# Two-layer gated attention block with routed experts: GpSimd's row statistics and the expert weights' splits in another order

## The chip, the cores and the metric

The kernel runs on one core of a Trainium2 chip. The metric is the device time of one execution in microseconds (us). Engines are named as the profile names them: PE is TensorE (PEld its weight loads), DVE is VectorE, ACT is ScalarE, POOL is GpSimd, SP issues DMAs.

## The reference

16 sequences of 512 rows with 512 columns pass through two layers. The change lies in the first half of the first layer and in what prepares its routing:

```python
x = x + tanh(g_xattn[0]) * attention0(layernorm(x), ctx)      # 16 heads of 32, 120 keys a sequence
x = x + tanh(g_ffn[0])   * routed_ffn(layernorm(x))           # 8 experts
x = x + tanh(g_xattn[1]) * attention1(layernorm(x), ctx)
x = x + tanh(g_ffn[1])   * ternary_linear(layernorm(x))

# routed_ffn: the expert of a row is argmax(softmax(x @ Wg + bg)) % 8,
# the row's result relu(x @ We[e] + be[e]) times the winning probability
# layernorm: (x - mean) / sqrt(var + 1e-5), over the 512 columns
```

## The kernel before

Everything is in float32; a product of matrices is made in three passes over a high and a low part (hi, lo) of each operand, lines 120 to 122. ScalarE copies the high part, VectorE subtracts it from the whole to get the low part.

The program has stages: `prepare` (up to about 210 us), `attend_and_route` (the first attention and the choice of experts, to about 1008 us), `run_experts` (to about 1255 us), `attend_context` and `quantized_layer`. The change is in `attend_and_route`. There, each engine has one instruction stream for all batches, written as a function `iteration(b, odd, s, r, route, attend, prefetch)`. A batch is one sequence in four tiles of 128 rows. Iteration b does the attention of batch b (`attend`), the gate and the choice of experts for batch b - 1 (`route`), and loads and projects batch b + 1 (`prefetch`). Batches 0 to 2 are straight code, batches 3 to 14 run in a loop (`Fori`) of six turns of two batches, batch 15 (`attend` and `route`, no `prefetch`) and the iteration 16 (`route` alone) are straight code again. I call the pass of one batch through the loop a turn, so it has twelve. Inside the loop a wait whose value depends on the batch is made against a register (`wait_apart`, line 57 and after).

The order of work is written out by hand, engine by engine, and an engine takes its instructions in that order. The parts that matter:

- TensorE ends an iteration with the four output projections (`back`, into `attend_sums`, one for each tile). The next iteration begins with the scores of head group 1, then it transposes tiles 0 and 1 of the normalized rows of the batch before (`turn_routed`, line 784; in the profile the source is called attend_xn), then comes `query` 2, `weigh` 0, `gate` 0, the transposes of tile 2, and so on. In iteration 16 nothing stands between the last `back` and those transposes.
- VectorE takes each output projection from PSUM and adds it to the rows (`add_up`, line 1161); that also gives the sum of each row. Between the tiles it places the rows of the batch before (`place_rows`, `chances`). In batch 15 it also makes two splits of expert weights (`expert_lo`, line 1166: 128 x 2048, raw weights minus their high part, both in SBUF), of experts 0 and 3.
- GpSimd makes of a tile's row sum the mean (`mean_routed`, line 1314), ScalarE sums the squares (`square_of`, line 969), and GpSimd makes the scale and the normalized rows (`normalize_routed`, lines 1320, 1323, 1325 and, 512 wide, 1328).
- ScalarE in batch 15: squares of tiles 0 and 1, high parts of the weights of experts 0 and 3 (`expert_hi`, line 963), square of tile 2, high part of expert 7. Iteration 16 begins on ScalarE with the high part of the transposed rows (`routed_hi`, line 927), whose low part VectorE makes (`routed_lo`, line 1048); then come the square of tile 3 and the high part of expert 5.
- In iteration 16 VectorE takes the four gate sums (`gate_logits`, line 1099) and searches the winner of each row (`gate_best`: lines 1105 and 1107). Then `choose` (the one-hot product, line 1118), the ranks from TensorE, the place of each row, the plan of the experts' slots, and the remaining four splits. GpSimd's own part in it is two splits (line 1341) and the scatter of the rows (line 1336).

## Time and profile before

| | us |
|---|---|
| median of 3 timed runs | 1540.11 (1538.57 to 1540.85) |
| the profiled execution | 1542.0, span 1540.2 |
| granted clock of TensorE, mean | 0.959 of full speed |
| PE, DVE, ACT, POOL busy | 1418.4, 1059.5, 776.3, 673.7 |
| one turn of the loop | 46 |

A row of the timeline is: start in us from the span's start, duration, engine, line, operation, output<-inputs, how many instructions of that kind are merged in it; in brackets the idle time of the engine just before and what ended it. An engine's instructions overlap a little: the next may start before the one ahead has fully ended.

### The profile page before, as it was taken

The page shows a single profiled execution, that of the slowest core. Times are in us where ns is not written, and L with a number is a line of the kernel's source. Part 1 is how long each engine was busy: PE and PEld are TensorE (multiplying, and loading weights), DVE is VectorE, ACT ScalarE, POOL GpSimd, SP SyncE. Part 2 cuts the span into 40 slices and gives each one's busy share as a digit, 9 for nine tenths or more (in the row PEclk, how much of TensorE's full clock was granted, in tenths as well). Part 3 has the DMA queues.
Part 4 walks back from the last instruction along what each step waited for, and adds up shares of the span by engine and source line. Part 5 has one row for each costly group of instructions (what it writes and reads, how often), then busy time and mean ns, then how long its engine had stood idle before and what let it go on. Part 6 is the DMA issues. An engine that isn't in the chain of part 4 may idle for free. (4 is left out here: it accounts for less than half of the span.)

```text
span 1540.2 us, 26313 instructions
## 1 busy us (share of the span) xinstructions
PE 1418.4 (92%) x7479; PEld 1045.0 (68%) x7490; DVE 1059.5 (69%) x2166; ACT 776.3 (50%) x1711; POOL 673.7 (44%) x1063
## 2 busy tenths in 40 slices
PE   7999978999999999999999998469999956999598
PEld 6888855777777777777777775358877744766365
DVE  5586745666667666677666675658878852899698
ACT  3321124555556555556555554535555532777554
POOL 0022232454343554333454332626666653554486
PEclk9999988999999999999999998779999987999799
DMA  6889860112111212111212104558777747664055
GB/s 204 237 281 306 277 197 20 46 70 75 52 41 64 74 67 74 58 45 51 74 67 74 66 14 137 203 162 238 233 232 236 229 144 233 209 193 113 35 205 205
DMA packets 105732, 213.40 MB, mean 139 GB/s; under 512 B 9728, under 2 KB 24064, under 8 KB 105664
## 3 DMA queue, kind: packets, MB, share of 16 engines
q1 hardware_dynamic: 94864, 176.96, 37.0%
q0 software_dynamic: 10800, 35.60, 5.9%
q8 instruction: 34, 0.56, 0.1%
q14 instruction: 34, 0.28, 0.1%
HBM read 132.34 MB, written 80.19 MB: 138 GB/s over the span
## 5 line engine op out<-in xcount | busy, mean ns | idle before, releaser
L945 ACT ACTIVATE attend_weights<-attend_score,attend_shift 120x512 f32<-120x512 f32 x256 | 172.8, 693 | 68.9 <-DVE attend_shift L1076 68.9
L1314 POOL TENSOR_SCALAR attend_minus_mean<-attend_row_sum 128x1 f32<-128x1 f32 x64 | 16.2, 253 | 340.4 <-DVE attend_x L1161 340.3
L1076 DVE TENSOR_REDUCE attend_shift<-attend_score 120x4 f32<-120x2048 f32 x64 | 146.0, 2282 | 2.9 <-PE attend_score L821 2.9
L1048 DVE TENSOR_TENSOR attend_x_t_lo<-attend_turns,attend_x_t_hi 128x512 fp32r<-128x512 f32 x128 | 86.7, 687 | 74.2 <-ACT attend_x_t_hi L927 74.2
L927 ACT ACTIVATE attend_x_t_hi<-attend_turns 128x512 fp32r<-128x512 f32 x128 | 74.7, 600 | 97.6 <-PE attend_turns L784 97.5
L120 PE MATMUL experts_sums<-expert_w,experts_x_t_lo 128*128 x284 | 119.3, 420 | 0.3 <-DVE experts_x_t_lo L1469 0.3
L122 PE MATMUL experts_sums<-expert_w,experts_x_t_hi 128*128 x284 | 112.7, 397 | 0.0
L121 PE MATMUL experts_sums<-expert_w,experts_x_t_hi 128*128 x284 | 112.6, 397 | 0.0
L120 PE MATMUL attend_sums<-wo_hi,attend_out_t_lo 128*128 128x512 f32 x256 | 103.9, 406 | 5.5 <-DVE attend_out_t_lo L1069 5.2
L120 PE MATMUL attend_sums<-attend_x_t_hi,wq_lo 128*128 128x512 f32 x256 | 106.6, 417 | 1.4 <-DVE attend_x_t_lo L1048 1.4
L120 PE MATMUL attend_sums<-wg_hi,attend_x_t_lo 128*128 128x512 f32 x256 | 106.3, 415 | 0.8 <-DVE attend_x_t_lo L1048 0.8
L1429 POOL DMA_INDIRECT results<-experts_x,experts_to x71 | 80.4, 1132 | 56.4 <-DVE experts_moments L1480 31.9
L121 PE MATMUL attend_sums<-wg_lo,attend_x_t_hi 128*128 128x512 f32 x256 | 101.7, 397 | 0.0
L122 PE MATMUL attend_sums<-wg_hi,attend_x_t_hi 128*128 128x512 f32 x256 | 101.6, 397 | 0.0
L122 PE MATMUL attend_sums<-attend_x_t_hi,wq_hi 128*128 128x512 f32 x256 | 101.6, 397 | 0.0
L121 PE MATMUL attend_sums<-attend_x_t_lo,wq_hi 128*128 128x512 f32 x256 | 101.5, 396 | 0.0
L122 PE MATMUL attend_sums<-wo_hi,attend_out_t_hi 128*128 128x512 f32 x256 | 100.8, 394 | 0.0
L121 PE MATMUL attend_sums<-wo_lo,attend_out_t_hi 128*128 128x512 f32 x256 | 100.7, 393 | 0.0
L1161 DVE SCALAR_TENSOR_TENSOR attend_x<-attend_sums,gates,attend_x 128x512 f32<-128x512 f32 x64 | 48.0, 750 | 72.3 <-PE attend_sums L122 71.7
L1525 ACT ACTIVATE experts_inner<-experts_inner 128x512 f32<-128x512 f32 x71 | 44.9, 632 | 99.1 <-DVE experts_inner L1491 99.1
L784 PEld LDWEIGHTS attend_turns<-ident,attend_xn 128*128 128x128 f32 x512 | 61.0, 144 | 40.7 <-issue 14.8
L784 PE MATMUL attend_turns<-ident,attend_xn 128*128 128x128 f32 x512 | 76.0, 283 | 12.7 <-POOL attend_xn L1328 5.3
(281 smaller groups left out, 3936.7 us busy)
## 6 DMA issues: line engine op xcount, KB each, us to landing
experts_x<-routed SPq DMA_DIRECT2D x71, 258.0 KB, 3.6
experts_bias<-in_L_ffn_be SPq DMA_DIRECT2D x71, 256.0 KB, 4.1
x<-results SPq DMA_DIRECT2D x16, 1028.0 KB, 7.7
attend_x<-in_x SPq DMA_DIRECT2D x16, 1024.0 KB, 5.6
out_x<-x SPq DMA_DIRECT2D x32, 512.0 KB, 2.8
raw<-in_x SPq DMA_DIRECT2D x8, 1024.0 KB, 8.4
prepare_raw<-in_x SPq DMA_DIRECT2D x8, 1024.0 KB, 8.5
expert_raw<-in_L_ffn_We SPq DMA_DIRECT2D x8, 1024.0 KB, 7.5
```

Of the source, the lines that this page charges most:

```text
L120: pe.matmul(out, left_lo, right_hi, start=first, stop=False)
L121: pe.matmul(out, left_hi, right_lo, start=False, stop=False)
L122: return pe.matmul(out, left_hi, right_hi, start=False, stop=last)
L784: last = pe.transpose(turns[:, bank, c, :], source[:, c * P:(c + 1) * P], consts["ident"][:])
L927: act.activation(out, turns[:, bank], ACT.Copy).then_inc(S[done], 1)
L945: act.activation(weights[0:KEYS, m % 2, g, :], score[0:KEYS, g, :], ACT.Exp, bias=shift[0:KEYS, m % 2, g:g + 1], accum_out=total[0:KEYS, m ...
L1048: dve.tensor_tensor(lo, turns[:, bank], hi.bitcast(F32), ALU.subtract).then_inc(S["turn_done"], 1)
L1076: dve.tensor_reduce(shift[0:KEYS, m % 2, :], score[0:KEYS], AX_X, ALU.max, negate=True).then_inc(S["shifted"], 1)
L1161: dve.scalar_tensor_tensor(x1[:, odd, i, 0:D], sums[:, bank, :], consts["gates"][:, 0:1], x[odd][:, i, :], ALU.mult, ALU.add, accum_out=ro ...
L1314: pool.tensor_scalar(minus_mean1[:, i:i + 1], row_sum1[:, i:i + 1], -1.0 / D, None, ALU.mult).then_inc(S["mean1_made"], 1)
L1429: pool.indirect_dma_start(t["results"], bass.IndirectOffsetOnAxis(ap=to[:, k:k + 1], axis=0), x[k][:, 0:RESULT], None).then_inc(stored[k], 16)
L1525: act.activation(inner[k % 2][:], inner[k % 2][:], ACT.Relu).then_inc(clipped, 1)
```

## The change

Three edits, all in the hand-written orders of `attend_and_route`. GpSimd, in every batch: mean and normalizing of tile 0, then of tile 1, 2, 3; before, the mean of tile i + 1 was taken ahead of normalizing tile i. Batch 15: ScalarE makes the high part of expert 0 between the squares of tiles 0 and 1, that of expert 3 stays behind the square of tile 1; VectorE makes the split of expert 0 behind adding tile 2 instead of ahead of it, and that of expert 3 behind tile 3. Iteration 16: VectorE searches the winners of tile 2 before it takes the gate sums of tile 3 instead of after.

```diff
@@ ScalarE
                 if attend:
                     square_of(b, odd, 0)
+                if attend and not prefetch:
+                    expert_hi(HI[0])
+                if attend:
                     square_of(b, odd, 1)
                 if attend and not prefetch:
-                    expert_hi(HI[0])
                     expert_hi(HI[1])
@@ VectorE
+                if route and not attend:
+                    gate_best(p, 2, logits_at[2])
                 if route:
                     logits_at[3] = gate_logits(s, p, 3)
+                if route and attend:
                     gate_best(p, 2, logits_at[2])
+                if route:
                     gate_best(p, 3, logits_at[3])
...
+                if attend:
+                    add_up(s, b, odd, 2)
                 if attend and not prefetch:
                     expert_lo(DVE_LO[0])
                 if attend:
-                    add_up(s, b, odd, 2)
+                    add_up(s, b, odd, 3)
                 if attend and not prefetch:
                     expert_lo(DVE_LO[1])
-                if attend:
-                    add_up(s, b, odd, 3)
@@ GpSimd
                 if attend:
-                    mean_routed(s, b, 0)
                     for i in range(TILES):
-                        if i + 1 < TILES:
-                            mean_routed(s, b, i + 1)
+                        mean_routed(s, b, i)
                         normalize_routed(b, odd, i)
```

## Rows read from the trace of the kernel before

**Rows 1.** The page, busy time of each engine over the span.
```profile
PE 1418.4 (92%) x7479; PEld 1045.0 (68%) x7490; DVE 1059.5 (69%) x2166; ACT 776.3 (50%) x1711; POOL 673.7 (44%) x1063
```
**Rows 2.** Waits of TensorE's matmuls, 400 to 946 us: total, times, longest.
```profile
PE attend_sums L120 <- DVE attend_out_t_lo L1069: 2.2, 10, 0.3
```
**Rows 3.** Timeline of TensorE in a turn, 551 to 556 us.
```profile
551.03 1.09 PE L784 MATMUL attend_turns<-ident,attend_xn 128*128 128x128 f32 x8
551.88 0.48 PE L120 MATMUL attend_sums<-attend_x_t_hi,wq_lo 128*128 128x512 f32 x1
...
554.78 1.06 PE L830 MATMUL attend_turns<-attend_weights,attend_v_shared 120*32 120x512 f32 x8
```
**Rows 4.** Timeline of GpSimd in the same turn: mean 1, normalizing tile 0, mean 2.
```profile
545.75 0.21 POOL L1314 TENSOR_SCALAR attend_minus_mean<-attend_row_sum 128x1 f32<-128x1 f32 x1 [2.51 <-DVE attend_x L1161]
546.42 0.19 POOL L1320 TENSOR_SCALAR attend_spread<-attend_square_sum 128x1 f32<-128x1 f32 x1 [0.45 <-ACT attend_square L969]
...
547.75 0.78 POOL L1328 TENSOR_SCALAR attend_xn<-attend_x 128x512 f32<-128x512 f32 x1 [0.22 <-POOL attend_x L1325]
548.49 0.22 POOL L1314 TENSOR_SCALAR attend_minus_mean<-attend_row_sum 128x1 f32<-128x1 f32 x1
```
**Rows 5.** Timeline of ScalarE there: squares of tiles 0 and 2, first high part.
```profile
545.41 0.73 ACT L969 ACTIVATE attend_square<-attend_x,attend_minus_mean 128x512 f32<-128x512 f32 x1
...
548.85 0.73 ACT L969 ACTIVATE attend_square<-attend_x,attend_minus_mean 128x512 f32<-128x512 f32 x1 [1.92 <-POOL attend_minus_mean L1314]
...
551.72 0.60 ACT L927 ACTIVATE attend_x_t_hi<-attend_turns 128x512 fp32r<-128x512 f32 x1 [2.05 <-PE attend_turns L784]
```
**Rows 6.** Timeline of VectorE in the last batch: adding tile 1, both splits.
```profile
959.20 0.75 DVE L1161 SCALAR_TENSOR_TENSOR attend_x<-attend_sums,gates,attend_x 128x512 f32<-128x512 f32 x1 [2.29 <-PE attend_sums L122]
...
962.94 2.29 DVE L1166 TENSOR_TENSOR expert_w<-expert_raw,expert_w 128x2048 fp32r<-128x2048 f32 x1 [1.78 <-ACT expert_w L963]
...
965.82 2.29 DVE L1166 TENSOR_TENSOR expert_w<-expert_raw,expert_w 128x2048 fp32r<-128x2048 f32 x1
```
**Rows 7.** Timeline of GpSimd there: mean 2, normalizing tile 1, two splits.
```profile
965.99 2.20 POOL L1314 TENSOR_SCALAR attend_minus_mean<-attend_row_sum 128x1 f32<-128x1 f32 x1 [3.63 <-DVE attend_x L1161]
...
969.50 0.77 POOL L1328 TENSOR_SCALAR attend_xn<-attend_x 128x512 f32<-128x512 f32 x1
...
979.94 9.15 POOL L1341 TENSOR_TENSOR expert_w<-expert_raw,expert_w 128x2048 fp32r<-128x2048 f32 x2
```
**Rows 8.** Timeline of ScalarE there: square 0, two high parts, routed_hi, square 3.
```profile
957.26 0.72 ACT L969 ACTIVATE attend_square<-attend_x,attend_minus_mean 128x512 f32<-128x512 f32 x1 [6.72 <-POOL attend_minus_mean L1314]
...
961.01 3.70 ACT L963 ACTIVATE expert_w<-expert_raw 128x2048 fp32r<-128x2048 f32 x2
...
970.74 0.58 ACT L927 ACTIVATE attend_x_t_hi<-attend_turns 128x512 fp32r<-128x512 f32 x1
...
971.98 0.71 ACT L969 ACTIVATE attend_square<-attend_x,attend_minus_mean 128x512 f32<-128x512 f32 x1
```
**Rows 9.** Timeline of TensorE there: transposes of tiles 0 and 1, first gate matmul.
```profile
964.44 0.60 PE L784 MATMUL attend_turns<-ident,attend_xn 128*128 128x128 f32 x4
970.33 1.12 PE L784 MATMUL attend_turns<-ident,attend_xn 128*128 128x128 f32 x4 [5.29 <-POOL attend_xn L1328]
972.10 0.79 PE L120 MATMUL attend_sums<-wg_hi,attend_x_t_lo 128*128 128x512 f32 x1 [0.65 <-DVE attend_x_t_lo L1048]
```
**Rows 10.** One group's durations (min/median/max, ns), and timelines at 285 us.
```profile
L1086 DVE TENSOR_TENSOR attend_v_shared<-attend_v,attend_share x64: 291/293/623, 231.8 to 946.8; 120x128 f32<-120x128 f32 x64
...
284.04 2.31 POOL L1303 TENSOR_SCALAR attend_xn<-attend_x,attend_scales 128x512 f32<-128x512 f32 x3
...
285.09 0.62 DVE L1086 TENSOR_TENSOR attend_v_shared<-attend_v,attend_share 120x128 f32<-120x128 f32 x1
```
**Rows 11.** Timeline of VectorE at the end of routing: a search, the one-hot product.
```profile
988.51 0.69 DVE L1107 FIND_INDEX8 attend_best_at<-attend_best,attend_logits 128x8 uint32<-128x512 f32 x1
...
989.63 0.19 DVE L1118 TENSOR_TENSOR attend_one_hot<-numbers,attend_expert 128x32 bf16<-128x32 f32 x1
```

## The prediction

> **What bounds the kernel now.** The page first: TensorE is busy 92% of the span, VectorE 69%, ScalarE 50%, GpSimd 44% [rows 1]. So an edit on GpSimd, ScalarE or VectorE is worth what TensorE stops waiting for, or what it starts waiting for. The second view is the waits of TensorE over the twelve turns of the loop: its matmuls wait for one thing alone, ten times, 2.2 us in all [rows 2]. In the loop TensorE never waits for GpSimd and has almost nothing to win; an edit there can only be free or cost. The third view is the timeline around the point where TensorE takes GpSimd's product, the normalized rows (xn1, line 1328) of tiles 0 and 1 of the batch just finished, in the loop [rows 3 to 5] and in the last batch [rows 6 to 9]. In the last batch TensorE stands 5.29 us for tile 1 of xn1 [rows 9]. There is something to win there.
>
> **Part 1, GpSimd's order in the loop.** Before, GpSimd takes mean 1 ahead of normalizing tile 0; after, tile 0 is finished first. No instruction is added or removed. Look at who is late. Mean 1 runs at 545.75. The normalizing of tile 0 starts at 546.42, since its square starts on ScalarE only at 545.41, behind other work [rows 4, 5]. It holds GpSimd until 548.49, where the next mean starts (2.07 us from 546.42) [rows 4]. The new mean 1 takes the place that mean 2 has now, 548.49, 2.74 us later than 545.75. Behind it come, each step by a row of the same batch: the square of tile 1 starts where that of tile 2 does now, 548.85 [rows 5]; square to normalizing is 1.01 us (545.41 to 546.42) [rows 4, 5]; normalizing 2.07 us, and its last instruction is over 0.04 us later (547.75 and 0.78 against 548.49) [rows 4]. So xn1 of tile 1 is there at 548.85 + 1.01 + 2.07 + 0.04 = 551.97, and TensorE starts some 0.06 us behind, 552.03 (as 970.33 behind 969.50 + 0.77 in the last batch [rows 7, 9]). Now TensorE transposes tiles 0 and 1 without a gap: eight transposes from 551.03, the next matmul at 551.88, so tile 1 starts half way, at 551.46 [rows 3]. The new wait is 0.57 us, and the restart costs nothing that I can read. TensorE works in order and what stands behind the transposes (the query projection, weighing, gates) is bound by it, so the wait is paid in full.
>
> Who else is behind it: ScalarE now has the square of tile 2 ahead of the first copy of the transposed rows (line 927, 551.72 [rows 5]). Mean 2 comes at 551.93, its square at 552.3 to 553.1, so that copy moves to 553.1 and VectorE's low half to about 553.7 to 554.4. TensorE needs this for the weighing at 554.78 + 0.57; 0.9 us is left. VectorE's search of score maxima, 2.3 us behind it, ends at 556.7; ScalarE comes to its result at about 557.8. Nothing more is late, and VectorE's later waits end with TensorE's sums. If that cover were gone, up to 0.9 us a turn would come on top.
>
> The loop has twelve turns: 12 x 0.57 = 6.8 us. The three batches ahead of it are straight code, where a relay is shorter (the 0.22 us that GpSimd idles ahead of 547.75 is a wait against a register [rows 4], and two more hand-overs have one): nothing to 0.57 us each. I take 0.2 us in all, nearer to nothing, as the three register waits come to about as much as the wait itself. **Sum of part 1: +7.0 us** (bounds, for hand-overs 0.1 us shorter or longer: 5.4, with nothing for the three batches, and 8.4).
>
> **Part 2, the last batch.** Now VectorE's first split of expert weights waits until 962.94 for ScalarE's two weight copies (961.01, 3.70 us), and the sum of tile 2 stands behind it; mean 2 therefore starts at 965.99 [rows 6 to 8], and by the old order nothing of tile 1 is normalized until then. After the change, with times of before: the square of tile 0 (957.26) is followed at once by normalizing, 957.26 + 1.01 + 2.07 = 960.3, less 0.2 since the register wait is not in straight code [rows 4, 8]; mean 1 at 960.1, its square 960.4, normalizing from 961.3, and its 512-wide instruction at 961.3 + 1.2 = 962.5. VectorE: tile 1 is added at 959.20 and a tile takes TensorE 2.7 us (two from 959.20 to 964.44, when it turns to its transposes, and 0.2 us, estimated, until the last sum is out [rows 6, 9]), so tile 2 is added at 961.9, and the first split starts with the end of that (0.75 us, the next a little before its end), at 962.6; its copy on ScalarE, half of the 3.70 us, is done at 960.1. The two meet within 0.1 us, and this matters: mean 2, normally 0.2 us, took 2.20 us beside a split of 2.29 us that had started 0.17 us before it [rows 6, 7], and the other way round VectorE's product of two SBUF tiles took 0.62 us at 285.09, median 0.293, while GpSimd was in its normalizing [rows 10]. The later one waits for the earlier. (The Trainium skill, SBUF — State Buffer, section Who interferes with whom, says that such a VectorE instruction and a GpSimd one that reads SBUF take a shared read port in turn and that the first to start keeps it. By that rule the gain below is 1 to 2 us, and 4.3 us without it; the two rows agree with it.)
>
> If GpSimd is first (I take this, 962.5 against 962.6): xn1 of tile 1 at 963.3, and TensorE's 5.29 us of waiting are gone. The split runs 963.3 to 965.5, mean 2 follows at 965.6, its square to 966.5, ScalarE's third weight copy 1.85 us, and the first copy of transposed rows starts at 968.4 instead of 970.74 [rows 8]: the gate matmul starts at 969.7 instead of 972.10 [rows 9], 2.4 us earlier. Most of the 5.29 us has turned into a wait for ScalarE. TensorE idles long all the same, so I leave the slow clock as it is (the first gate matmul 0.79 us against 0.48 [rows 3, 9]). If the split is first, mean 2 falls behind the second split as it does now, and the gate starts 0.3 us earlier.
>
> Third tile's search ahead: one search with its small instructions (0.7 us, the row is 0.69 [rows 11]) leaves the path between the last gate sum and the routing; it fits in VectorE's idle time before that sum. 0.7 us gained. But behind it the one-hot product (989.63, two SBUF inputs) [rows 11] comes near GpSimd's own two splits, which end at 979.94 + 9.15 = 989.09 [rows 7]. Their start follows tile 3, whose square starts at 971.98 now [rows 8] and at 970.6 then (tile 2's normalizing waits for the second split until 968.4 and ends at 970.4, mean 3 behind it), 1.4 us earlier: an end at 987.7. If the one-hot product has to wait for them, the gain is 989.63 - 987.7 = 1.9, not 2.4 + 0.7 = 3.1. I take 2.0 (bounds: 1.0, the split first; 4.3, no blocking anywhere, 3.6 + 0.7, the gate then at 968.5 behind the second split). The rest up to the experts follows the placing of rows and moves as one.
>
> **The sum.** 7.0 - 2.0 = +5.0 us. The profiled execution took 1542.0 us (span 1540.2); the three timed runs have 1540.11 as median. On the median: **1545.1 us**. A measurement of this kernel can tell about 0.2%, 3.1 us, from no change.
>
> **The rivals.** (1) The last batch gives all: no blocking between VectorE and GpSimd that counts, 4.3 us, and the loop costs 7.0: +2.7, 1542.8, no measurable change. For it: the meeting point is only estimated to 0.1 us. Against: the 2.20 us of mean 2. With the loop at its low bound of 5.4 it is +1.1. (2) Faster: the loop takes the 0.57 us out of a later wait of TensorE and pays nothing. Its place is the wait for the low half of the attention output (0.3 us, ten times) [rows 2]. It decides where that wait hangs on something that started before the transposes. Then the change is -4.3 us at best, 1535.8, and -2.0, 1538.1, with blocking. Against it: that wait is for TensorE's own weighing of the same turn, which moves with it. (3) The cover of 0.9 us in the loop is gone: VectorE's low half reaches the weighing too late. 0.3 us a turn more is +3.6, 1548.7. For it: three engines hand over in 2.4 us; against: each step is from a row. (4) The order in the code moves nothing because GpSimd is not late: excluded by mean 1 at 545.75 against 548.49.
>
> **How the numbers follow.** Forecast (with either engine first in the last batch) 0.68: 1542.5 to 1547.5, nearly all above 1543.2. Rival 1: 0.13, within 0.2%. Rival 2: 0.10, of which 0.06 faster by over 0.2%. Rival 3: 0.09, slower. Slower: 0.64 of the forecast and 0.09: 0.73. Within: 0.04 + 0.13 + 0.04 = 0.21. Faster 0.06. The range leaves out rival 2 and the far end of rival 3: 1541.5 to 1548.8.
>
> **What would show it.** In the loop, TensorE's transposes (L784) wait for GpSimd (xn, L1328) 0.5 to 0.6 us in each of twelve turns, mean 1 starts some 2.7 us later against the sums, and a turn is 0.57 us longer than now. In the last batch the wait of 5.29 us is gone and one of about 4 us stands in front of the first gate matmul, released by VectorE's low half; one of the normalizing instruction of tile 1 and the first split is longer than 0.8 or 2.3 us. One search stands between the last two gate sums. The prediction is wrong if the loop's turn keeps its length, or if the first gate matmul of the last batch comes over 3.6 us earlier against the end of the last back projection.

## The result, and the profile after

The changed kernel takes 1545.95 us (median of 20 runs, 1542.19 to 1553.5) against 1541.05 us of the kernel before on the same chip (20 runs): ratio 1.0039, 95% interval 1.0027 to 1.0051. It is slower, by more than the 0.2% that a measurement can tell. The forecast was 1545.1. The profiled execution has a span of 1544.2 us against 1540.2.

The page, busy time of each engine ([rows 1] of before):

```profile
PE 1420.2 (92%) x7489; PEld 1044.7 (68%) x7490; DVE 1059.4 (69%) x2166; ACT 777.1 (50%) x1711; POOL 673.2 (44%) x1063
```

No engine has more work. Waits of TensorE's matmuls in the loop, 400 to 952 us (total, times, longest; [rows 2]):

```profile
PE attend_turns L784 <- POOL attend_xn L1334: 4.8, 12, 0.4
PE attend_sums L120 <- DVE attend_out_t_lo L1071: 2.4, 11, 0.3
```

The first row is new: twelve waits for GpSimd, one a turn. The wait for the low half is what it was, 0.2 us each time. Timelines of the turn that [rows 3 to 5] show (from here on a row has start, duration, engine, line, operation, output <- input, and in brackets the idle time before it with its releaser); first TensorE, then GpSimd, then ScalarE:

```profile
553.79 0.66 PE L784 MATMUL attend_turns<-ident,attend_xn 128*128 128x128 f32 x4
554.85 0.65 PE L784 MATMUL attend_turns<-ident,attend_xn 128*128 128x128 f32 x4 [0.41 <-POOL attend_xn L1334]
555.26 0.48 PE L120 MATMUL attend_sums<-attend_x_t_hi,wq_lo 128*128 128x512 f32 x1
```
```profile
545.78 0.23 POOL L1320 TENSOR_SCALAR attend_minus_mean<-attend_row_sum 128x1 f32<-128x1 f32 x1 [16.72 <-DVE attend_x L1163]
549.18 0.19 POOL L1326 TENSOR_SCALAR attend_spread<-attend_square_sum 128x1 f32<-128x1 f32 x1 [3.17 <-ACT attend_square L969]
...
550.51 0.77 POOL L1334 TENSOR_SCALAR attend_xn<-attend_x 128x512 f32<-128x512 f32 x1 [0.22 <-POOL attend_x L1331]
551.25 0.22 POOL L1320 TENSOR_SCALAR attend_minus_mean<-attend_row_sum 128x1 f32<-128x1 f32 x1
552.62 0.19 POOL L1326 TENSOR_SCALAR attend_spread<-attend_square_sum 128x1 f32<-128x1 f32 x1 [1.14 <-ACT attend_square L969]
...
553.95 0.77 POOL L1334 TENSOR_SCALAR attend_xn<-attend_x 128x512 f32<-128x512 f32 x1 [0.22 <-POOL attend_x L1331]
```
```profile
548.17 0.73 ACT L969 ACTIVATE attend_square<-attend_x,attend_minus_mean 128x512 f32<-128x512 f32 x1
...
551.61 0.72 ACT L969 ACTIVATE attend_square<-attend_x,attend_minus_mean 128x512 f32<-128x512 f32 x1 [2.62 <-POOL attend_minus_mean L1320]
...
555.05 0.72 ACT L969 ACTIVATE attend_square<-attend_x,attend_minus_mean 128x512 f32<-128x512 f32 x1 [2.62 <-POOL attend_minus_mean L1320]
...
555.77 0.58 ACT L927 ACTIVATE attend_x_t_hi<-attend_turns 128x512 fp32r<-128x512 f32 x1
```

Mean 1 (551.25) now stands behind the normalizing of tile 0, and the squares of tiles 1 and 2 wait 2.62 us for their means. Tile 1 is ready at 554.72 instead of in time, and the four transposes of tile 0 are followed by a gap. From the start of the last transpose of tile 0 to the first of tile 1 it is 0.11 us in each of the twelve turns of before and 0.68 us (once 0.69, once 0.62) here: 0.57 us more. From one batch's first sum to the next it is 45.94 us before and 46.62 us after (mean of ten), 0.68 more.

The last batch, after ([rows 6 to 9] of before). VectorE, GpSimd, ScalarE, TensorE:

```profile
970.12 0.75 DVE L1163 SCALAR_TENSOR_TENSOR attend_x<-attend_sums,gates,attend_x 128x512 f32<-128x512 f32 x1 [0.79 <-PE attend_sums L122]
...
970.80 2.31 DVE L1168 TENSOR_TENSOR expert_w<-expert_raw,expert_w 128x2048 fp32r<-128x2048 f32 x1
973.03 0.74 DVE L1163 SCALAR_TENSOR_TENSOR attend_x<-attend_sums,gates,attend_x 128x512 f32<-128x512 f32 x1
...
973.70 2.28 DVE L1168 TENSOR_TENSOR expert_w<-expert_raw,expert_w 128x2048 fp32r<-128x2048 f32 x1
976.93 0.69 DVE L1050 TENSOR_TENSOR attend_x_t_lo<-attend_turns,attend_x_t_hi 128x512 fp32r<-128x512 f32 x1 [0.95 <-ACT attend_x_t_hi L927]
```
```profile
970.71 2.87 POOL L1334 TENSOR_SCALAR attend_xn<-attend_x 128x512 f32<-128x512 f32 x1
973.55 0.22 POOL L1320 TENSOR_SCALAR attend_minus_mean<-attend_row_sum 128x1 f32<-128x1 f32 x1
...
986.01 9.14 POOL L1347 TENSOR_TENSOR expert_w<-expert_raw,expert_w 128x2048 fp32r<-128x2048 f32 x2
```
```profile
973.80 0.72 ACT L969 ACTIVATE attend_square<-attend_x,attend_minus_mean 128x512 f32<-128x512 f32 x1 [2.60 <-POOL attend_minus_mean L1320]
...
974.52 1.89 ACT L963 ACTIVATE expert_w<-expert_raw 128x2048 fp32r<-128x2048 f32 x1
976.33 1.06 ACT L927 ACTIVATE attend_x_t_hi<-attend_turns 128x512 fp32r<-128x512 f32 x2
```
```profile
972.64 0.60 PE L784 MATMUL attend_turns<-ident,attend_xn 128*128 128x128 f32 x4
973.64 0.66 PE L784 MATMUL attend_turns<-ident,attend_xn 128*128 128x128 f32 x4 [0.40 <-POOL attend_xn L1334]
977.68 0.80 PE L120 MATMUL attend_sums<-wg_hi,attend_x_t_lo 128*128 128x512 f32 x1 [3.39 <-DVE attend_x_t_lo L1050]
```

Here the reader sees the wait of 5.29 us, forecast to be gone, shrunk to 0.40, and 3.39 us in front of the first gate matmul in its place. GpSimd's 512-wide instruction took 2.87 us instead of 0.77, beside a split that started 0.09 us **after** it.

The end of the routing, VectorE ([rows 11]), a search and what follows:

```profile
993.93 0.68 DVE L1109 FIND_INDEX8 attend_best_at<-attend_best,attend_logits 128x8 uint32<-128x512 f32 x1
994.65 0.54 DVE L1115 TENSOR_SCALAR attend_expert_u<-attend_best_at 128x4 uint32<-128x4 uint32 x1
...
995.43 0.19 DVE L1120 TENSOR_TENSOR attend_one_hot<-numbers,attend_expert 128x32 bf16<-128x32 f32 x1
```

L1115, the first instruction of the choice of experts, took 0.54 us; GpSimd's two splits end at 986.01 + 9.14 = 995.15, just ahead of it.

**Where the time went**, by the two profiled executions. Measured from the batches' first sums and the first instruction of the next stage (GpSimd's IOTA, at 1008.50 before and 1014.55 after): ahead of batch 0 +0.46; batches 0 to 2 +0.31; from batch 3 to batch 15 +7.43; last batch and routing -2.15 (52.35 to 50.20 us); the stages behind -2.04. Together +4.0. The +7.43 are 12 x 0.68 = 8.2 less about 0.7: a stretch at the lower clock (granted clock 0.50, 1.2 GHz) begins in an idle time of TensorE of 4.91 us in batch 15, the same in both, and lies at 945.78 to 956.02 in the one and 953.17 to 963.41 in the other. Work starts again at 947.25 and 956.10, so that before has 8.8 us of the slow stretch left for its work and after 7.3. The windows of the two kernels show it (window, length, PE busy, PEld, DVE, ACT, POOL, with counts, granted clock, DMA share, GB/s), before first:

```profile
947.25:956.02 8.77, 7.34 (x22) 4.12 (x23) 1.58 (x5) 1.30 (x3) 0.00 (x0) 0.50 0.40 121
```
```profile
956.10:963.41 7.31, 5.88 (x17) 3.33 (x18) 1.58 (x5) 1.30 (x3) 0.00 (x0) 0.50 0.31 105
```

### The profile page after: what moved, and what is told of

Its sections match the earlier page's. It is cut to its first block and busy times, and to the rows that moved or that the text cites. A ratio compares the mean times of both kernels' runs of the same rounds, so it can differ in the third digit from the quotient of the medians.

```text
span 1544.2 us, 26323 instructions
## 1 busy us (share of the span) xinstructions
PE 1420.2 (92%) x7489; PEld 1044.7 (68%) x7490; DVE 1059.4 (69%) x2166; ACT 777.1 (50%) x1711; POOL 673.2 (44%) x1063
```

## The experiments

Ratios are to the kernel before, timed side by side on the same chip, with 95% intervals. The diffs are excerpts. e2, e3 and e4 are edits of the kernel after, e1, e5 and e7 of the kernel before; e6, e8 and e9 are edits of e2, e10 of e9, and e11 and e12 of e10. "Against the transposes" means: time behind the start of TensorE's last transposes of tile 0 in the last batch (964.44 in [rows 9], 972.64 above). On that scale:

| kernel | turn, us | gap in the turn | tile 1 | first gate | last gate sum | one-hot | next stage |
|---|---|---|---|---|---|---|---|
| before | 45.94 | 0.11 | 5.89 | 7.65 | 22.59 | 25.19 | 44.06 |
| after | 46.62 | 0.68 | 1.00 | 5.04 | 20.42 | 22.79 | 41.91 |
| e1 | 46.59 | 0.70 | 0.43 | 7.76 | 22.88 | 25.48 | 43.80 |
| e2 | 45.93 | 0.11 | 0.97 | 5.01 | 19.52 | 22.76 | 41.49 |
| e3 | 46.05 | 0.12 | 0.43 | 4.88 | 19.38 | 23.20 | 41.98 |
| e4 | 46.99 | 1.24 | 1.42 | 7.49 | 22.46 | 24.46 | 42.84 |
| e5 | 45.91 | 0.11-0.17 | 5.86 | 7.65 | 22.34 | 24.93 | 43.33 |
| e6 | 45.93 | 0.11 | 0.97 | 5.01 | 19.51 | 22.76 | 41.53 |
| e7 | 45.93 | 0.11 | 5.87 | 7.65 | 22.29 | 24.90 | 43.29 |
| e8 | 45.94 | 0.11 | 1.05 | 5.10 | 19.61 | 21.61 | 40.13 |
| e9 | 45.93 | 0.11 | 0.97 | 3.21 | 19.54 | 21.54 | 40.11 |
| e10 | 45.94 | 0.11 | 0.98 | 3.22 | 15.70 | 19.08 | 37.94 |
| e11 | 45.94 | 0.11 | 0.98 | 3.22 | 15.73 | 17.89 | 41.91 |
| e12 | 45.81 | 0.11 | 1.01 | 3.26 | 17.11 | 19.16 | 38.95 |

The columns of the gate hold a part that is not order: a stretch at the lower clock lies around the first gate matmuls, and not at the same place in each profiled execution. It covers 4.4 us from the first gate matmul on before (969.68 to 976.50), 6.2 us after (977.06 to 983.89) and 3.4 us in e2 (968.60 to 972.01); in e10 there is none up to the last gate sum.

### e1: GpSimd's order alone

```diff
                 if attend:
-                    mean_routed(s, b, 0)
                     for i in range(TILES):
-                        if i + 1 < TILES:
-                            mean_routed(s, b, i + 1)
+                        mean_routed(s, b, i)
                         normalize_routed(b, odd, i)
```

> The kernel before with one edit: GpSimd takes mean and normalizing tile by tile, in every batch. My theory (the new order makes TensorE wait for GpSimd in each of the twelve turns of the loop, and the last batch's other two edits give about 2 us back): a turn is 46.6 us instead of 45.93, the batches 0 to 2 cost 0.2 to 0.3 us, the last batch gains nothing (the first gate matmul starts 7.5 to 7.8 us behind the transposes of tile 0, as before), so the whole is 8 us slower, ratio 1.005. Rival (what costs lies in the last batch's edits, or in ScalarE's and VectorE's changed code, not in GpSimd's order): a turn stays at 45.93 us, ratio 1.000.

Measured: 1545.89 us, ratio 1.0062 (1.0039 to 1.0086). The turn is 46.59 us, with the wait for GpSimd twelve times, 5.0 us. Without the new order of VectorE and ScalarE the last batch wins nothing at the first gate (7.76 against 7.65), although tile 1 is there early (0.43). So this order alone makes the whole loss.

### e2: the new order in the last batch alone

```diff
                 if attend:
-                    for i in range(TILES):
-                        mean_routed(s, b, i)
-                        normalize_routed(b, odd, i)
+                    if not prefetch:
+                        for i in range(TILES):
+                            mean_routed(s, b, i)
+                            normalize_routed(b, odd, i)
+                    else:
+                        mean_routed(s, b, 0)
+                        for i in range(TILES):
+                            if i + 1 < TILES:
+                                mean_routed(s, b, i + 1)
+                            normalize_routed(b, odd, i)
```

> The kernel after, but GpSimd keeps the old order in batches 0 to 14 and takes the new one in batch 15 alone. My theory: the loop's turn is 45.93 us again, TensorE never waits for GpSimd in it, and the last batch keeps its 2 us: ratio 0.9987, 2 us faster than before and 8 us faster than the kernel after. Rival (the loop's cost comes with the straight code of the last batch): ratio as of the kernel after, 1.003 to 1.004.

Measured: 1536.78 us, ratio 0.9995 (0.998 to 1.001). The turn is back at 45.93 us, and the next stage starts 2.57 us earlier against the transposes. In time this gain of 2.6 us (0.17%) cannot be told from nothing; it is the traces that show it.

### e3: the stall taken away at its start

```diff
+                if attend and prefetch:
+                    square_of(b, odd, 0)
                 if route:
                     gate_mass(p, 3)
-                if attend:
+                if attend and not prefetch:
                     square_of(b, odd, 0)
```

> The kernel after with one edit on ScalarE: in batches 0 to 14 the square of tile 0 is taken ahead of the gate's fourth exponential (gate_mass 3, 0.7 us) instead of behind it. My theory (the relay that TensorE waits for starts with this square, which comes late because ScalarE is busy): it starts 0.7 us earlier, the normalized rows of tile 1 are there 0.7 us earlier, more than the 0.57 us that TensorE waits, so the wait in the loop is gone and a turn is 45.9 to 46.0 us: ratio 0.9987. Rival (the relay is held by VectorE's sums or GpSimd's own queue, or the turn is longer because VectorE's work moved): a turn stays at 46.6 us, ratio 1.004.

Measured: 1538.87 us, ratio 1.0003 (0.9987 to 1.002), where 0.9987 was expected. The twelve waits are gone (gap 0.11 to 0.13) with GpSimd's order kept. The cause of the stall is therefore the late square of tile 0, with all that now queues behind it. The turn is still 0.11 us longer than before; that rest has no wait of its own in the trace (0.07 us of it are there when the weighing starts), and what it is stays open. The kernel also gave a second look at the meeting in the last batch, with GpSimd further ahead (its 512-wide instruction, then VectorE's first split):

```profile
964.95 0.77 POOL L1336 TENSOR_SCALAR attend_xn<-attend_x 128x512 f32<-128x512 f32 x1
965.69 2.26 POOL L1322 TENSOR_SCALAR attend_minus_mean<-attend_row_sum 128x1 f32<-128x1 f32 x1
```
```profile
965.12 2.73 DVE L1170 TENSOR_TENSOR expert_w<-expert_raw,expert_w 128x2048 fp32r<-128x2048 f32 x1
```

GpSimd started 0.17 us ahead and kept its 0.77; the split took 2.73 instead of 2.29, and mean 2 then waited for it (2.26).

### e4 and e5: one power more in both orders

```diff
                 pool.wait_ge(S["spread1_made"], n)
+                if i == 0:
+                    pool.tensor_tensor(extra[:], spread1[:, i:i + 1], half[:, 0:1], ALU.pow)
```

> The kernel after, with GpSimd taking the power of tile 0 (one column, 0.57 us and 0.08 us around it) a second time into a spare column, in every batch. My theory: the relay is in the path in full, so a turn grows by the whole 0.65 us, from 46.62 to about 47.3 us, and TensorE's wait from 0.57 to 1.2 us. Rival (part of the wait is slack that something else sets): a turn grows by clearly less, or not at all.

> The kernel before with one extra power (0.57 us, into a column nobody reads) in GpSimd's normalizing of tile 0 of each batch, the same dose that the changed kernel had. Theory: in the old order tile 1 is normalized with about 0.5 us to spare, so the dose of 0.57 us (0.65 us with its gap) is nearly swallowed: the wait ahead of the transposes of tile 1 stays below 0.25 us and the turn between 45.93 and 46.1 us. Rival: the old order has no slack either, TensorE is paced by GpSimd in both, and the turn grows by 0.4 us or more, as it did in the changed kernel (0.37).

The power is written to a new column in SBUF, `extra`, declared ahead of the normalized rows; no other experiment but e12 has it.

Measured: on the changed kernel (e4) one run of 1551.45 us; the gap grows from 0.68 to 1.24 us, nearly the whole dose, and the turn from 46.62 to 46.99, 0.37 us. On the kernel before (e5) one run of 1539.9; the gap stays at 0.11 to 0.17, and the turn at 45.91. TensorE's waits for GpSimd, 410 to 945 us, in e4:

```profile
PE attend_turns L785 <- POOL attend_xn L1337: 11.4, 12, 1.0
```

So the old order had at least 0.5 us to spare, and the new one none. That the turn of e4 grows by less than its gap does not show that a wait is given back. In e4, e5 and e12, the three kernels with the column `extra`, the matmuls of the gates are shorter than in all others, stall or no stall; here before, then e5 (min/median/max in ns):

```profile
L121 PE MATMUL attend_sums<-wg_lo,attend_x_t_hi x192: 390/394/397, 418.3 to 939.8; 128*128 128x512 f32 x192
L121 PE MATMUL attend_sums<-wg_lo,attend_x_t_hi x189: 387/389/398, 420.6 to 939.6; 128*128 128x512 f32 x189
```

e12, which has no stall and no dose, turns in 45.81 us where before takes 45.94, 0.13 less. Against a turn shortened by that, e4's grows by 0.50 of the 0.56 us, so the wait is paid nearly in full, as the prediction had it. That the place of the tiles in SBUF does this was not tried apart.

e4 shows one thing more, in the last batch: its first gate matmul comes at 7.49, hardly earlier than before (7.65), though GpSimd's and VectorE's orders are those of the kernel after. GpSimd comes later there by the dose, and the first split starts ahead of it (GpSimd, then VectorE's first split):

```profile
975.71 2.21 POOL L1334 TENSOR_TENSOR attend_x<-attend_minus_mean,attend_x 128x1 f32<-128x1 f32 x1
...
978.76 2.25 POOL L1321 TENSOR_SCALAR attend_minus_mean<-attend_row_sum 128x1 f32<-128x1 f32 x1
```
```profile
975.58 2.29 DVE L1169 TENSOR_TENSOR expert_w<-expert_raw,expert_w 128x2048 fp32r<-128x2048 f32 x1
```

The split holds GpSimd 2.0 us ahead of its 512-wide instruction, mean 2 starts at 978.76, behind the start of the second split (978.45), and waits for that too: the prediction's case of the split first, at its price. So of the last batch's gain at the gate, 2.6 us, nearly all hangs on GpSimd having no more than its 512-wide instruction of tile 1 left when the first split starts.

### e6 and e7: the search ahead

```diff
-                if route and not attend:
-                    gate_best(p, 2, logits_at[2])
                 if route:
                     logits_at[3] = gate_logits(s, p, 3)
-                if route and attend:
                     gate_best(p, 2, logits_at[2])
-                if route:
                     gate_best(p, 3, logits_at[3])
```

e6 is e2 with this edit; e7 is the kernel before with the edit the other way round.

> The kernel with the new order in the last batch alone, but with the third tile's search put back behind the last gate sum. Theory: the expert choice (the instruction two ahead of the one-hot product) waits for the end of GpSimd's own two splits anyway, which in that kernel lie 22.5 us behind the last transposes of tile 0; so the 0.7 us of the search is idle time of VectorE wherever it stands, the one-hot product stays at 22.8 us (within 0.15) and the next stage starts as before within 0.15 us. Rival: the search is on the path, and both come about 0.5 to 0.7 us later.

> The kernel before with nothing but the third tile's search ahead of the last gate sum. Theory: the last gate sum comes at 22.6 us behind the transposes of tile 0, the splits of GpSimd end at about 24.65; the one-hot product at 25.19 has at most 0.1 to 0.4 us to win before it stands at the end of the splits: the next stage starts 0 to 0.4 us earlier. Rival: the whole search is gained, 0.7 us. In time nothing that can be measured either way.

Measured: e6 (one run, 1535.32 us) has the one-hot product at 22.76, as e2 has it; e7 (one run, 1539.76 us) 2.61 us behind its last gate sum, as before has it (2.60). The first instruction of the choice in e2, then in e6, timelines of VectorE:

```profile
984.46 1.42 DVE L1115 TENSOR_SCALAR attend_expert_u<-attend_best_at 128x4 uint32<-128x4 uint32 x1
```
```profile
986.18 0.82 DVE L1115 TENSOR_SCALAR attend_expert_u<-attend_best_at 128x4 uint32<-128x4 uint32 x1
```

With the search ahead it comes 0.6 us earlier and takes 0.6 us longer (1.42 against 0.82 us). The search was worth nothing in e2 and in the kernel before. In the kernel after, whose last gate sum comes 0.9 us later than e2's, L1115 waited only 0.37 us of its 0.54, so that by these rows the search is worth an estimated 0.2 us there.

### e8: GpSimd with one split

(VectorE's row of splits at the end starts one later, so that it stays four.)

```diff
-        DVE_LO, POOL_LO = (0, 3, 4, 1, 6, 2), (7, 5)
+        DVE_LO, POOL_LO = (0, 3, 7, 4, 1, 6, 2), (5,)
...
                 if route:
                     routed_lo(r, p, 1)
+                if not attend:
+                    expert_lo(DVE_LO[2])
```

> The kernel with the new order in the last batch alone, and there the split of expert 7 (4.6 us on GpSimd, 2.3 us on VectorE) moved from GpSimd to VectorE's idle time ahead of the third low half. Theory (VectorE's choice waits for GpSimd's own splits): with one split on GpSimd, its end is 4.6 us earlier, nothing holds the choice, and the one-hot product starts some 2.1 us behind the last gate sum instead of 3.2: the next stage starts 1 to 1.3 us earlier than in that kernel, ratio to the kernel before 0.9985 to 0.9995. Rival (the choice is late by its own chain, the placing is bound elsewhere): no change, ratio as in that kernel; or later, if the split on VectorE holds up the low halves.

Measured: 1534.92 us, ratio 0.9984 (0.9969 to 0.9998). GpSimd's split, then VectorE's choice:

```profile
977.46 4.64 POOL L1349 TENSOR_TENSOR expert_w<-expert_raw,expert_w 128x2048 fp32r<-128x2048 f32 x1
```
```profile
983.89 0.17 DVE L1115 TENSOR_SCALAR attend_expert_u<-attend_best_at 128x4 uint32<-128x4 uint32 x1
```

With the split over at 982.10 the choice takes 0.17 us, and the one-hot product comes 2.00 us behind the last gate sum instead of 3.24. That VectorE's choice waits for GpSimd's splits is thereby shown. In e9 too, with the split over at 985.51, it takes 0.17 us, and in the seven kernels where it starts 0.19 us or more before the split's end it ends some 0.04 us behind that end. The next stage starts 1.36 us earlier than in e2.

### e9: transposed copies ahead of the weights' copies

```diff
                 if route:
                     routed_hi(r, 1)
+                if not attend:
+                    expert_hi(HI[2])
...
                 if route:
                     routed_lo(r, p, 1)
+                if not attend:
+                    expert_lo(DVE_LO[1])
+                    expert_lo(DVE_LO[2])
```

(with `expert_hi(HI[2])` and `expert_lo(DVE_LO[1])` taken out of iteration 15, and the lists of e8).

> The kernel with the new order in the last batch alone, and there the third high weight copy of ScalarE moved behind the copies of the transposed rows, and the splits that VectorE has ahead of the low halves (experts 3 and 7, the latter from GpSimd) behind the second low half. Theory: ahead of the first gate matmul TensorE waits for ScalarE's transposed copy, which stands behind the third weight copy of 1.9 us; without it the first gate matmul comes 3.35 us behind the transposes of tile 0 instead of 5.0, the one-hot product at 19.8 instead of 22.8 us, and the next stage 3 us earlier than in that kernel: some 5.5 us ahead of the kernel before, ratio 0.9955 to 0.998. Rival: the weight work that is moved comes back later, where experts or gate sums wait for it, and less than 1.5 us of it is gained.

Measured: 1535.17 us, ratio 0.9976 (0.9961 to 0.9992). The first gate matmul comes at 3.21, as forecast (1.8 us earlier), but the last gate sum at 19.54, where e2 has it. GpSimd, mean 3 and spread 3:

```profile
969.58 2.25 POOL L1322 TENSOR_SCALAR attend_minus_mean<-attend_row_sum 128x1 f32<-128x1 f32 x1
972.76 1.24 POOL L1328 TENSOR_SCALAR attend_spread<-attend_square_sum 128x1 f32<-128x1 f32 x1 [0.93 <-ACT attend_square L969]
```

The two VectorE splits, 969.26 to 973.95, hold both, and tile 3 is late. TensorE is also at the lower clock from 977.60 to 981.01, in tile 3's gate. The rival was right: the work came back in another place.

### e10: one split behind the low half

```diff
                 if not attend:
                     expert_lo(DVE_LO[1])
-                    expert_lo(DVE_LO[2])
...
                 if route:
                     square_of(p, 1 - odd, 3)
+                if route and not attend:
+                    routed_hi(r, 2)
                 if not attend:
                     expert_hi(HI[3])
```

(`routed_hi(r, 2)` is left out at its old place in iteration 16, and the row of splits at the end is five.)

> The kernel with the transposes ahead of the third weight copy won 1.8 us at the first gate matmul and lost it at the third gate sum: two VectorE splits one behind the other held GpSimd's mean 3 for 2.25 us and its spread 3 for 1.24 us. Here one split (expert 3) stays behind the second low half, that of expert 7 goes to the row of splits at the end, and ScalarE's third transposed copy goes ahead of the fourth weight copy and the first exponential. Theory (the splits' hold on GpSimd is what cost it): mean 3 is still held by one split, but tile 3 is normalized 2 us earlier; the gate sums 3 and 4 come 2 to 4 us earlier against the transposes of tile 0 (16.75 and 19.54 us there), and the one-hot product is then held by GpSimd's one split, near 19.5 us; the next stage starts 1.5 to 2.5 us earlier than in that kernel, ratio to the kernel before 0.995 to 0.9975. Rival: the gate sums are bound elsewhere, and less than 0.7 us comes of it.

Measured: 1534.91 us, ratio 0.9969 (0.9954 to 0.9984): faster than both kernels. The last gate sum comes at 15.70 (forecast 2 to 4 us earlier, it is 3.8), the next stage 2.2 us earlier than in e9. Not all of the 3.8 us is order: e9 has a stretch at the lower clock in its gate, e10 none, and e12, with e10's order up to the last gate sum and such a stretch (963.96 to 967.37), has it at 17.11, 1.4 us later than e10. The one-hot product is not touched by that (19.08 and 19.16), as it is held by something else. What stands in the way now is again the choice behind GpSimd's split:

```profile
978.63 4.55 POOL L1351 TENSOR_TENSOR expert_w<-expert_raw,expert_w 128x2048 fp32r<-128x2048 f32 x1
```
```profile
981.66 1.56 DVE L1119 TENSOR_SCALAR attend_expert_u<-attend_best_at 128x4 uint32<-128x4 uint32 x1
```

The split ends at 983.18, and L1119 takes 1.56 us, to 983.22.

### e11: GpSimd's split ahead of the scatters

```diff
-                else:
+                if attend and not prefetch:
                     for e in POOL_LO:
                         expert_lo(e)
```

> The same kernel, with GpSimd's one split (expert 5, 4.6 us) ahead of the four row scatters of the batch before (5 us) instead of behind them. Theory (VectorE's choice waits for the end of that split): the split then ends some 5 us earlier, at about 15 us behind the transposes of tile 0, before the choice is due, and the one-hot product starts 2.0 us behind the last gate sum, some 1 to 2 us earlier than in that kernel. Rival: the scatters, now 4.6 us later, hold up the scatters of the last batch, or the split blocks VectorE's small instructions between the gate sums, and nothing or less than nothing comes of it.

Measured: 1537.49 us, ratio 0.9984 (0.9968 to 1.0). The one-hot product does come 1.2 us earlier (17.89), but then VectorE stands:

```profile
983.99 0.19 DVE L1143 TENSOR_REDUCE attend_rank_sum<-attend_rank_own 128x4 f32<-128x32 f32 x1
989.56 0.16 DVE L1146 SCALAR_TENSOR_TENSOR attend_place<-attend_expert,attend_rank_sum 128x4 uint32<-128x4 f32 x1 [5.38 <-DMA routed<-attend_x,attend_place]
```

`place` (L1146) is written only when the scatters of the batch before are done (a wait on `scattered` stands ahead of it), and their fourth instruction comes at 18.2 instead of 13.3 us. The 5.4 us of waiting (984.18 to 989.56) took the gain and 4 us more. This is the rival's case; its step is the placing of the rows, ahead of the scatters.

### e12: VectorE's last splits behind the last scatter

```diff
             iterations(pool, iteration)
+            pool.memset(extra[:], 0.0).then_inc(S["issued"], 1)
...
+            dve.wait_ge(S["issued"], 1)
             for e in DVE_LO[2:]:
                 expert_lo(e)
```

> The kernel with one split behind the second low half, and VectorE's five last splits now start only when GpSimd has issued the fourth scatter of the last batch. In the kernel before, in the changed one and in all others the fourth scatter's instruction takes 3.04 us on GpSimd where the others take 0.97, and VectorE's row of splits starts just ahead of it. Theory (a split on VectorE holds up GpSimd's scatter instruction too): the fourth takes about 1 us, and the next stage, which starts 9.2 us behind it, starts some 2 us earlier against the one-hot product (18.9 us there, 16.9 here); the splits end 1 us later and are not needed before: ratio to the kernel before 0.995 to 0.997. Rival: the next stage waits for the eight writes of the pad rows on SyncE's queue (9.9 us from issue to end), not for the fourth scatter, and gains nothing, or the fourth scatter takes 3 us for another reason.

Measured: 1532.82 us (5 runs), ratio 0.9953 (0.9939 to 0.9967). GpSimd's fourth scatter in e10 and then in e12, then VectorE's splits in e12:

```profile
990.03 3.04 POOL L1346 DMA_INDIRECT routed<-attend_x,attend_place  x1 [0.30 <-issue]
1002.31 0.19 POOL L1427 IOTA experts_pad_row<- 128x71 int32 x1 [9.24 <-POOLq L54]
```
```profile
985.49 0.96 POOL L1348 DMA_INDIRECT routed<-attend_x,attend_place  x1 [0.30 <-issue]
...
998.70 0.19 POOL L1430 IOTA experts_pad_row<- 128x71 int32 x1 [12.13 <-POOLq L54]
```
```profile
986.60 11.10 DVE L1173 TENSOR_TENSOR expert_w<-expert_raw,expert_w 128x2048 fp32r<-128x2048 f32 x5 [1.10 <-POOL attend_extra L1380]
```

The fourth scatter takes 0.96 us instead of 3.04: VectorE's split held it up. But the next stage starts 19.79 us behind the one-hot product, not 16.9 as forecast; in e10 it was 18.86. It starts 12.25 us behind the end of the fourth scatter, where all others have 8.7 to 9.5 us, so something else ended last in e12: most likely the last split, whose end (997.70) is 1.0 us ahead of it, and to start the splits 1.1 us later costs about that. In e10 and e11, with five splits as well, it is 1.3 and 1.1 us, in the kernels with four 2.9 to 3.7, so that there it may be either. The rival, that the next stage waits for the pad writes on the SP queue, is not excluded for the other kernels: by the queue's rows these end 5.8 to 6.4 us ahead of it in e10, e11 and the kernels before and after, and 7.2 us ahead of it in e12 (991.46). None of this was tried apart.

The ratio is the best of all, but it is not owed to this edit as far as the traces tell. Its turns take 45.81 us, 0.13 less than e10's, 12 x 0.13 = 1.6 us in the loop; e12 too has the column `extra` and with it the shorter gate matmuls of e4 and e5. Ahead of batch 0 this profiled execution is 2.5 us ahead of e10's; why, the traces do not show. The intervals of e10 and e12 overlap.

## Why the total was right, and which of its steps were not

**The loop.** By its steps: mean 1 in the place of mean 2, normalizing of tile 1 2.07 us behind its start, transposes of tile 1 half way. The forecast gap was 0.57 us, and it is 0.57 us in each turn; mean 1 comes 2.73 us later against the batch's first sum (forecast 2.74). The 0.9 us of cover for the first transposed copy held: ScalarE has the square of tile 2 ahead of it (555.05), and no wait of the weighing shows. One term was too small: "the restart costs nothing that I can read". The turn is 0.68 us longer, 0.11 more than the gap; for twelve turns 8.2 instead of 6.8 us. e3, which has no gap, keeps 0.11 of it, so it need not be the restart; 0.08 of it are there by the weighing (L830). The three batches ahead cost 0.31 (forecast 0.2). Some 0.7 us came back by where a stretch of the slower clock fell, which the sum didn't have.

**The last batch.** The sum said -2.0 and the trace -2.15, but not by the steps named. (1) "GpSimd first": it was, by 0.09 us (forecast 0.1), but "the later one waits for the earlier" failed for this tie by the recorded starts; the earlier waited, 2.1 us. It held with GpSimd 0.17 us ahead (e3) and with the split 0.13 us ahead (e4). (2) "If the split is first, mean 2 falls behind the second split as it does now, and the gate starts 0.3 us earlier": true in e4 (0.16 us earlier), not here, where the split went first in effect, though recorded later. What it held was the last instruction of tile 1's normalizing, and between the splits stands the sum of tile 3 (973.03, 0.74 us); mean 2 started at 973.55, ahead of the second split at 973.70. The gate came 2.6 us earlier (forecast 2.4): the third weight copy of 1.89 us and the square of tile 2 stood ahead of the copy as worked out, and the two errors left the result alone. That is luck: in e4, with GpSimd one instruction further back, it is 0.16 us. (3) The search ahead, 0.7 us: nothing where it was tried (e6, e7), an estimated 0.2 here. "I leave the slow clock as it is" failed as well: with the gate earlier, more of it fell into the slow stretch (6.2 us instead of 4.4), which cost 0.9 us by the sum over the gate; 0.4 us of that came back at tile 3, whose first gate matmul starts 0.37 us behind its transposes and not 0.79, so that the last gate sum gained 2.17 of the 2.61 us. (4) The block by GpSimd's own splits was right in kind (e8), and it is why 2.0 and not 3.1 was taken: the splits ended at 22.5 against the transposes (forecast 987.7 - 964.4 = 23.3), and the one-hot product came at 22.8. The blocked instruction was another, the one two ahead of it, and the block took only 0.37 us here; the slow clock had taken the rest. In e2, where the slow stretch is shorter, the block takes 1.25 us and the one-hot product comes at the same 22.8. The product gained 2.4 us and the next stage 2.15, so "moves as one" was off by 0.25.

**The rivals.** Rival 1 (the last batch gives 4.3 us) is excluded by 2.15. Rival 2 (the loop pays nothing) by e1 and e3, and e4 shows no more than 0.06 of 0.56 us given back. Rival 3 (cover gone) by the timeline. Rival 4 by the twelve waits.

**The total.** 7.0 - 2.0 = +5.0 forecast; the medians differ by 4.9, the profiled executions by 4.0. In these, the stages behind were 2.0 us shorter, which the sum did not have; without that they would differ by 6.05, of which 0.46 lie ahead of batch 0. That the medians come so near to the sum is therefore partly luck. Before, the slow stretch that follows a long idle time lies at 1259.81 to 1290.53 and reaches 9.4 us past the restart of TensorE at 1281.1; after, it ends 3.5 us past. That is where a stretch falls, and no row ties it to the edits; over all fourteen profiled executions these stages take 527.2 to 532.2 us. e1 and e2, timed side by side, are 9.1 us apart (1545.89 and 1536.78), of which the turns make 12 x 0.66 = 7.9.

## What to carry to other kernels

Where the same code runs in several stages, ask in each which engine is late for the first step of the chain that is reordered: one and the same order helped in the last batch, where the square of tile 0 starts at once, and cost 0.6 us a turn in the loop, where it stands behind other work. Where two engines meet within a tenth of a microsecond over a shared resource, price both outcomes to the end of the chain, look in each for the short instruction that slips into a gap, and see how far the good outcome is from the bad one: here one instruction of GpSimd. Where an experiment adds even one column to memory, give its comparison the same column. And before an instruction is moved ahead, look for what the one behind it waits for: the search's 0.7 us came out of idle time and went into another wait.

## What the runs showed of the hardware

- **Who waits when VectorE's split of two SBUF operands meets a GpSimd instruction that reads SBUF.** With GpSimd's recorded start 0.07 to 0.13 us ahead of the split's (after, and seven of the experiments), GpSimd waited 2.1 us and the split hardly at all; 0.17 us ahead (e3), GpSimd kept its 0.77 us and the split waited 0.44. With the split 0.13 us ahead (e4), GpSimd waited 2.0 us. The Trainium skill (SBUF — State Buffer, section Who interferes with whom) says that the one that issues first keeps the shared ports for the whole instruction: e3 and e4 agree; the eight with 0.07 to 0.13 us agree only if the order of issue is not that of the recorded starts, which no run here can show.
- **Small VectorE instructions and GpSimd's splits.** The uint32 instruction on 128x4 (L1115) waited for the end of GpSimd's split in all seven kernels where it came clearly earlier (0.22 us in e12 to 2.00 us in e3), and took 0.17 us where the split was over or within 0.13 us of its end (before, e1, e4, e5, e8, e9, e11). The searches and sums of the same stretch kept their times.
- **GpSimd's scatter and VectorE's splits.** A scatter instruction of 0.96 us took 3.04 us beside a split (e10) and 0.96 without (e12).
- **Length of the gate matmuls.** With one more column in SBUF (e4, e5, e12) their median was 0.389 us, in before, after and e10 0.394, and 0.13 us a turn went with it; the cause is not shown.
